# A two-layer graph network: all gathers of layer 0 first, the sums kept in DRAM until their scatters

### What does this kernel compute?

```python
edge_index = jnp.stack([src, dst])            # 50,000 edges, sorted by dst
# layer 0
agg = jax.ops.segment_sum(x[src], dst, num_segments=N)
h = (1.0 + eps) * x + agg
h = h @ W1.T + b1
mean = jnp.mean(h, axis=0)
var = jnp.mean(jnp.square(h - mean), axis=0)
h = gamma * (h - mean) * jax.lax.rsqrt(var + BN_EPS) + beta
out = jax.nn.relu(h) @ W2.T + b2
x = layernorm(x + out)
# layer 1: attention over the same edges, a feed-forward part, three layer norms
```

### What was edited?

All gathers are issued before the first scatter. The buffer of sums shrinks to 12 batches. The sync engine stores each batch of sums (256 KB) to a new DRAM tensor `sums_out`; the scalar queue brings it back into a second buffer of 16 batches (`sums_back`), from which the scatters read. `JOIN_AT` becomes 6, where it was 56. The zeroing of `agg` (50 parts) is issued by the sync engine one part per batch, where its 40 last parts had been issued ahead of the first batch.

```diff
-KEEP = 48
+SUMS = 12
+BACK = 16
-    JOIN_AT = NB - KEEP + 6
+    JOIN_AT = 6
-        sums = sb("l0_sums", [P, KEEP, T, D])
+        sums = sb("l0_sums", [P, SUMS, T, D])
+        sums_back = sb("l0_sums_back", [P, BACK, T, D])
 # gpsimd
-                for i in range(NB + KEEP):
-                    if i < NB:
-                        if i >= S:
-                            pool.wait_ge(total_ready, i - S + 1)
-                        for t in range(T):
-                            gather_rows(pool, rows[:, i % S, t, :], x, ...)
-                    b = i - KEEP
-                    if b == 0:
-                        for n in range(3):
-                            pool.wait_ge(s_zero[n], len(range(n, NZ, 3)) * 16)
-                    if b >= 0:
-                        pool.wait_ge(sums_ready, b + 1)
-                        for t in range(T):
-                            scatter_rows(pool, agg, ..., sums[:, b % KEEP, t, :], ...)
+                for i in range(NB):
+                    if i >= S:
+                        pool.wait_ge(total_ready, i - S + 1)
+                    for t in range(T):
+                        gather_rows(pool, rows[:, i % S, t, :], x, ...)
+                for n in range(3):
+                    pool.wait_ge(s_zero[n], len(range(n, NZ, 3)) * 16)
+                for b in range(NB):
+                    pool.wait_ge(reloaded[b % S], (b // S + 1) * 16)
+                    for t in range(T):
+                        scatter_rows(pool, agg, ..., sums_back[:, b % BACK, t, :], ...)
                     if b >= S - 1:
                         pool.wait_ge(scattered[(b + 1) % S], (b - S + 1) // S * T * 16 + T * 16)
                         pool.sem_inc(batches_in, 1)
 # sync
-                for z in range(z_first, NZ):
-                    zero_part(sp, z)
                 for i in range(NB):
+                    if z_first + i < NZ:
+                        zero_part(sp, z_first + i)
                     sp.wait_ge(sums_ready, i + 1)
                     if i >= S:
                         sp.wait_ge(sided[i % S], i // S * 32)
+                        sp.wait_ge(kept[i % S], i // S * 16)
                     for end, p in enumerate((0, P - 1)):
                         sp.dma_start(side_rows(side, i, end), ...)
+                    sp.dma_start(sums_out[i], sums[:, i % SUMS]).then_inc(kept[i % S], 16)
 # scalar
+                def reload(b):
+                    act.wait_ge(kept[b % S], (b // S + 1) * 16)
+                    if b >= S:
+                        act.wait_ge(reloaded[b % S], b // S * 16)
+                    if b >= BACK:
+                        act.wait_ge(scattered[b % S], (b - BACK) // S * T * 16 + T * 16)
+                    act.dma_start(sums_back[:, b % BACK], sums_out[b]).then_inc(reloaded[b % S], 16)
                 for i in range(NB):
                     act.wait_ge(total_ready, i + 1)
-                    b = i - KEEP
+                    b = i - SUMS
                     if b >= 0:
-                        act.wait_ge(scattered[b % S], (b // S + 1) * T * 16)
+                        act.wait_ge(kept[b % S], (b // S + 1) * 16)
                         act.wait_ge(sided[b % S], (b // S + 1) * 32)
                     act.activation(sums[:, i % SUMS], ...)
+                    if 0 <= b < BACK:
+                        reload(b)
+                for b in range(BACK, NB):
+                    reload(b)
```

More of the change, by code:

```diff
@@ L114, in build @@
     Z_FIRST = min(10, NZ)
-    assert NB > KEEP + 2 * S
+    assert NB > BACK + 2 * S
     agg = nc.dram_tensor("agg", [N, D], F32).ap()
@@ L120, in build @@
     rows_side = nc.dram_tensor("rows_side", [2, NI, D], F32).ap()
+    sums_out = nc.dram_tensor("sums_out", [NB, P, T, D], F32).ap()
     soft_side = nc.dram_tensor("soft_side", [NI, 2 * H], F32).ap()
@@ L424, in build @@
         clear()
-        layer0_sums(nc, sem, NB, NG, N, NI, CI, PI, group, geometry, x, agg, rows_side[0], ident, idx_cols, dst_cols,
+        layer0_sums(nc, sem, NB, NG, N, NI, CI, PI, group, geometry, x, agg, sums_out, rows_side[0], ident, idx_cols, dst_cols,
                     need, same_item, count_item, row_item, zero_part, Z_FIRST, NZ, s_zero, eps1, half, W1T, gamma_col,
@@ L462, in side_rows, with layer0_sums @@
     return view[bass.ds(i, 1), :, end, :]
-def layer0_sums(nc, sem, NB, NG, N, NI, CI, PI, group, geometry, x, agg, side, ident, idx_cols, dst_cols, need,
+def layer0_sums(nc, sem, NB, NG, N, NI, CI, PI, group, geometry, x, agg, sums_out, side, ident, idx_cols, dst_cols, need,
                 same_item, count_item, row_item, zero_part, z_first, NZ, s_zero, eps1, half, W1T, gamma_col, beta_col,
                 bn_scale, bn_shift):
-    JOIN_AT = NB - KEEP + 6
+    JOIN_AT = 6
     with ExitStack() as part:
@@ L504, in layer0_sums @@
         sided = [sem(f"l0_sided{s}") for s in range(S)]
+        kept = [sem(f"l0_kept{s}") for s in range(S)]
+        reloaded = [sem(f"l0_reloaded{s}") for s in range(S)]
         batches_in = sem("l0_batches_in_agg")
@@ L516, in _ @@
                 last_row = pool.to_reg(N - 1)
-                for i in range(NB + KEEP):
-                    if i < NB:
-                        if i >= S:
-                            pool.wait_ge(total_ready, i - S + 1)
-                        for t in range(T):
-                            gather_rows(pool, rows[:, i % S, t, :], x, idx_cols[:, i, 0, t:t + 1].bitcast(U32),
-                                        last_row).then_inc(gathered[i % S], 16)
-                    b = i - KEEP
-                    if b == 0:
-                        for n in range(3):
-                            pool.wait_ge(s_zero[n], len(range(n, NZ, 3)) * 16)
-                    if b >= 0:
-                        pool.wait_ge(sums_ready, b + 1)
-                        for t in range(T):
-                            scatter_rows(pool, agg, idx_cols[:, b, 2, t:t + 1].bitcast(U32), sums[:, b % KEEP, t, :],
-                                         last_row).then_inc(scattered[b % S], 16)
+                for i in range(NB):
+                    if i >= S:
+                        pool.wait_ge(total_ready, i - S + 1)
+                    for t in range(T):
+                        gather_rows(pool, rows[:, i % S, t, :], x, idx_cols[:, i, 0, t:t + 1].bitcast(U32),
+                                    last_row).then_inc(gathered[i % S], 16)
+                for n in range(3):
[3 more added lines that the diff above has]
+                    for t in range(T):
+                        scatter_rows(pool, agg, idx_cols[:, b, 2, t:t + 1].bitcast(U32), sums_back[:, b % BACK, t, :],
+                                     last_row).then_inc(scattered[b % S], 16)
                     if b >= S - 1:
@@ L555, in _ @@
                         sp.wait_ge(sided[i % S], i // S * 32)
+                        sp.wait_ge(kept[i % S], i // S * 16)
                     for end, p in enumerate((0, P - 1)):
-                        sp.dma_start(side_rows(side, i, end), sums[p:p + 1, i % KEEP]).then_inc(sided[i % S], 16)
+                        sp.dma_start(side_rows(side, i, end), sums[p:p + 1, i % SUMS]).then_inc(sided[i % S], 16)
+                    sp.dma_start(sums_out[i], sums[:, i % SUMS]).then_inc(kept[i % S], 16)
                 for s in range(S):
@@ L582, in _ @@
             def _(act):
+                def reload(b):
[5 more added lines that the diff above has]
+                    act.dma_start(sums_back[:, b % BACK], sums_out[b]).then_inc(reloaded[b % S], 16)
                 for i in range(NB):
                     act.wait_ge(total_ready, i + 1)
-                    b = i - KEEP
+                    b = i - SUMS
                     if b >= 0:
-                        act.wait_ge(scattered[b % S], (b // S + 1) * T * 16)
+                        act.wait_ge(kept[b % S], (b // S + 1) * 16)
                         act.wait_ge(sided[b % S], (b // S + 1) * 32)
-                    act.activation(sums[:, i % KEEP], cols(total[:, i % 2]), ACT.Copy).then_inc(sums_ready, 1)
+                    act.activation(sums[:, i % SUMS], cols(total[:, i % 2]), ACT.Copy).then_inc(sums_ready, 1)
+                    if 0 <= b < BACK:
+                        reload(b)
+                for b in range(BACK, NB):
+                    reload(b)
             @block.vector
```

### What does the profiler show before the change?

How to read it: one execution, slowest core, us unless ns; L and a number is a source line. 1 busy time by engine, 2 the same in 40 slices (tenths; PEclk the granted TensorE clock), 3 DMA queues, 4 the chain that set the end, 5 groups by cost and what they waited for, 6 DMA issues and landing times. The chain is left out here.

```text
span 4985.2 us, 79782 instructions
## 1 busy us (share of the span) xinstructions
PE 3959.0 (79%) x20337; PEld 2768.3 (56%) x20337; DVE 2625.0 (53%) x7776; ACT 2217.9 (44%) x4505; POOL 3686.8 (74%) x4373
## 2 busy tenths in 40 slices
PE   1542222466899979899898888884999999999997
PEld 1432222465566658888887778872444444444443
DVE  2110000344799953333333332335899999998997
ACT  0100000000688853222222222222888888888887
POOL 2777777770799987777777777773777777777777
PEclk9655555899999989889889998986999999999999
DMA  7611111799788854333333333432344443434342
GB/s 258 254 49 45 45 44 58 248 331 304 250 287 285 288 177 137 122 123 123 123 123 123 123 123 120 125 102 90 121 136 137 137 135 135 135 135 135 135 136 88
DMA packets 452982, 753.42 MB, mean 151 GB/s; under 512 B 127128, under 2 KB 140020, under 8 KB 452888
## 3 DMA queue, kind: packets, MB, share of 16 engines
q1 hardware_dynamic: 355806, 571.87, 34.6%
q0 software_dynamic: 63168, 117.46, 7.9%
q10 hardware_dynamic: 33914, 62.97, 3.4%
HBM read 504.46 MB, written 259.46 MB: 153 GB/s over the span
## 5 line engine op out<-in xcount | busy, mean ns | idle before, releaser
L818 POOL TENSOR_TENSOR n_norms_root<-n_norms_spread,half 128x12 f32<-128x12 f32 x205 | 467.2, 2279 | 357.4 <-DVE n_norms_spread L808 357.4
L1623 PE MATMUL n_lin_p<-n_hT,Wf_s 128*128 128x512 f32 x1568 | 706.1, 593 | 1.9 <-ACT n_hT L1645 1.9
L1603 PE MATMUL n_lin_p<-n_act_T,Wf_s 128*128 128x512 f32 x1568 | 703.3, 591 | 3.5 <-DVE n_wT L1679 3.5
L1659 ACT ACTIVATE n_act_T<-n_lin_p,bf_col 128x512 f32<-128x512 f32 (+1 forms) x784 | 537.3, 686 | 290.5 <-PE n_lin_p L1623 288.6
L662 PE MATMUL l_total<-l_rows,l_same 128*128 128x128 f32 x784 | 189.2, 418 | 510.5 <-issue 494.2
L446 POOL DMA_INDIRECT l_rows<-in_x,idx_cols x392 | 399.7, 1020 | 197.9 <-issue 197.6
L446 POOL DMA_INDIRECT e_xs<-x,e_idx x392 | 403.4, 1029 | 125.2 <-issue 116.0
L441 POOL DMA_INDIRECT agg<-l_sums,idx_cols x392 | 404.8, 1033 | 119.4 <-issue 117.6
L441 POOL DMA_INDIRECT agg<-e_att,e_idx x392 | 389.7, 994 | 124.7 <-issue 119.1
L1402 POOL DMA_INDIRECT e_xd<-x,e_idx x392 | 392.9, 1002 | 119.6 <-issue 119.6
L662 PEld LDWEIGHTS l_total<-l_rows,l_same 128*128 128x128 f32 x784 | 164.6, 311 | 545.3 <-issue 540.7
(11 more groups left out here) (233 smaller groups left out, 9974.2 us busy)
## 6 DMA issues: line engine op xcount, KB each, us to landing
n_agg<-agg SPq DMA_DIRECT2D x390, 256.0 KB, 3.5
l_x<-in_x SPq DMA_DIRECT2D x195, 256.0 KB, 4.1
l_agg<-agg SPq DMA_DIRECT2D x195, 256.0 KB, 4.0
n_x<-in_x SPq DMA_DIRECT2D x195, 256.0 KB
x<-n_o ACTq DMA_DIRECT2D x195, 256.0 KB
e_x_rows<-x SPq DMA_DIRECT2D x195, 256.0 KB
skipped<-e_skip SPq DMA_DIRECT2D x195, 256.0 KB, 3.4
n_x<-x SPq DMA_DIRECT2D x195, 256.0 KB, 2.7
```

The source lines that it names most:

```text
L818: pool.tensor_tensor(n.root[:, u], n.spread[:, u], by_kind(half), ALU.pow).then_inc(n.root_ready, 1)
L1603: mm = pe.matmul(lin2_p[:, 0:t * p], Wf2_s[:, f, :], act_T[:, ub % 2, f, 0:t * p], start=(f == 0), stop=(f == F - 1))
L1623: pe.matmul(lin1_p[:, f, 0:t * p], Wf1_s[:, f * D:(f + 1) * D], hT[:, ub % S, 0:t * p], start=True, stop=True).then_inc(lin1_ready, 1)
L1659: act.activation(act_T[:, ub % 2, f, 0:t * p], lin1_p[:, f, 0:t * p], ACT.Gelu, bias=bf1_col[:, f:f + 1]).then_inc(gelu_ready, 1)
```

### How fast was the old version?

| what | value |
|---|---|
| median time | 4987.85 us |
| time of the profiled execution | 4986.99 us |
| its span in the trace | 4985.2 us |
| GpSimd: 392 gathers of `x` (layer 0) | 399.7 us busy, 1020 ns each |
| GpSimd: 392 scatters to `agg` (layer 0) | 404.8 us busy, 1033 ns each |
| TensorE: `l_total`, 784 matmul instructions | 189.2 us busy |
| VectorE: `l_h`, 196 groups | 146.8 us busy, 750 ns each |
| `l_x` and `l_agg` reads | 195 of 256 KB each, 4.1 and 4.0 us to landing |

### Did it help?

Change in run time: -2.3%.

The changed kernel takes 4871.72 us (median of four runs, 4870.03 to 4883.89) against 4987.96 us before (median of four, 4985.41 to 4994.66): ratio 0.977, 95% interval 0.9752 to 0.9789, so 116 us less. The forecast was 4,894 us with a range down to 4,878: the direction was right, the size was forecast too small, and the median lies 6 us under the range.

The account below looks back on a forecast made before the run. In layer 0's sums, GpSimd's issues and then DMA-bound reads set the time. Gathers to 597, reads from 637, plus 504 of scatters to 1141, last sum near 1155 instead of 1251: about 95 us saved, 4,894 us, range 4,878 to 4,918.

Parts of the forecast that it names:

- Where the time went: Layer 0's sums: gathers first let joins go early, node reads begin near 637 us, 270 us earlier; about 95 us saved.
- The end is the later of two chains: Layer 0's sums: after the joins, reads follow the scatters at 18 groups per 50 us where 28 were possible.
- What paces the reads: Node reads before the change: bound by the DMA engines, share 0.98, 28 groups per 50 us.
- The round trip is hidden: 98 stores beside gathers keep their pace; 98 reloads, worth 4.5 group reads per 50 us, still fit: 22.5 against 28.
- The pace of the loaded scatters: 368 scatters behind the joins, beside reads: 1.37 us each, 504 us from 637, ending at 1141.
- The tail: After the last scatter: six groups remain, 6 x 1.7 = 10 us; last sum near 1155 instead of 1251.
- The route to a slower kernel: Scatters beside reads and reloads slow to 1.65 us each, end moves by 103 us, about 4,997 us; slower chance 0.03.

### Why was the prediction right in its direction and too small in its size?

**Where the time went: right.** The forecast said that the node reads start as soon as the joins are in, that the joins could come some 270 us earlier, and that the scatters then hide the reads. The reads began at 644.2 us instead of 908.1, and the 118 us between the last scatter and the last group's `h` shrank to 6.4 (1128.2 to 1134.6). That the reads start before most of the scatters, and so no longer follow them, is the main cause of the measured 116 us, and it was shown by taking it alone away: with the joins put back behind batch 56 and the rest of the change kept, the kernel took 4984.8 us, as before the change (4987.2). The separate order of gathers and scatters has no worth of its own; its worth is that the joins, which need every gathered batch, can go out before most of the scatters.

**The end is the later of two chains: right.** With the joins behind batch 30 the reads began 123 us later than in the changed kernel and the time was 4868.5 us, no longer than the change's 4871.7. The reads need some 345 us from their start (342.5 before, 347 with the joins at 56). So the reads have over 100 us of slack now, and what bounds the stage is GpSimd's 791 indirect DMAs alone, from 81 to 1128 us.

**What paces the reads: wrong, without effect on the time.** The forecast called the reads bound by the DMA engines, from a share of 0.98. In the kernel before a group went out every 1.76 us with scatters beside the reads (share 0.97, 329 GB/s) and every 1.74 us without them (0.90, 295 GB/s); the sync engine, which issues the reads, waited only 2.8 us in 344 us for a free buffer. With reloads on the scalar queue beside full reads (the kernel whose joins went out after batch 30) the DMA engines moved up to 383 GB/s, and a group took 1.84 us. So the DMA engines had room, and the reloads hardly displaced the reads. Some 1.1 us of a group's time passed between its read of `x` and the next read of `agg`, and with the engines 0.51 busy a group still took 1.46 us: most of the pace is the sync engine's own issuing. This is read from traces and not tested by a run.

**The round trip is hidden: right.** Gathers kept their pace beside the stores, 123 in 160 us both before and after. With the stores and reloads left out, so that most scatters send another batch's sums, the kernel took 4875.5 us against 4871.7, though its scatters had to start 6.8 us later; so the round trip costs 3 to 4 us at most.

**The pace of the loaded scatters: wrong, some 13 us.** This is the term that was mis-sized. The forecast priced all 368 scatters behind the joins at 1.37 us, from a stretch of the kernel before with the DMA engines 0.98 busy, and so had the last one at 1141. Part of this was arithmetic: the row has 37 scatters in 50 us, which is 1.35 us each and not 1.37, 7 us over 368 scatters. Measured were 1.336 us each ((1127.23 - 642.42) / 363), and 28 scatters (seven batches), not the forecast's 24, lay ahead of the joins, which only shifts 5 us from one term to the other (start at 642.4 and not 637). On the 364 that remain, 1.37 - 1.336 makes 12 us; the last scatter ended at 1128.2. The premise that a full DMA load sets the price fell too: with the joins behind batch 30 the engines were 0.99 busy from 765 to 1125 us and a scatter took 1.341 us, while the kernel before took 1.384 ((1131.91 - 906.30) / 163) at 0.97. What makes that difference was not found; the measured pace beside reads lies between 1.33 and 1.38 in the six traces and does not follow the DMA share.

**The tail: wrong, some 8 us.** Forecast were 14 us from the last scatter (1141) to the last `h` (1155), of which six groups of 1.7 us make 10; the other 4 have no source. Five groups remained, and of those only the `agg` half: the sync queue's last five issues are reads of `agg` with no read of `x` between them, because `x` is read four groups ahead. They took 6.4 us, with DMA engines 0.34 busy in that stretch.

The two misses point the same way, 12 + 8 = 20 us, and the last `h` came at 1134.6 instead of 1155. A range with its lower end 16 us under the forecast left no room for both. The route to a slower kernel, scatters at 1.65 us beside reads and reloads, did not open: no trace has a mean above 1.39.

**The zeroing's new place was left out of the sum.** It costs nothing as made, but the small buffer of 12 batches needs it: with the zeros issued ahead of the first batch GpSimd stalled for 22.85 us and the kernel took 4893.8 us.

### What carries over to other kernels?

When a stage has a long stretch that leaves the DMA engines idle and then a stretch of transfers that waits for one late event, look for what that event really needs and reorder so that it comes early; spilling 25 MB through DRAM into the idle stretch cost nothing measurable here. Once two chains overlap, the gain stops at the longer one: here the start of the reads could move by 123 us without any effect. Size a pace from a stretch with the load that the new one will have, and a tail from what is really left at its start, halves of groups included. And before a stretch is called bound by the DMA engines because their share is near 1, look at whether the engine that issues the transfers ever waited: here it hardly did, and a second queue could move more beside it.

### What did the runs show of the hardware?

- The reads of 256 KB from one queue, as this kernel issues them, did not reach what the DMA engines can move. With reads alone (1132 to 1251 us before the change) they moved 295 GB/s at a share of 0.90; with scatters beside them 329 at 0.97; with scatters and reloads, in the kernel whose joins went out after batch 30, 372 at 1.03, with 28 groups read in those 50 us; and 415 GB/s at 1.02 where the zeroing ran beside gathers. So "bound by the DMA engines" in the forecast was too strong: a share near 1 left room for the reloads. The Trainium skill, HBM Reference, section "Specifications (TRN2)", gives about 358 GB/s per core where two cores share a domain, and about 425 GB/s for a core that streams alone. These traces, of a core that runs alone, agree: they pass the first number and stay under the second.
- Scatters kept issuing every 1.33 to 1.38 us beside 256 KB reads, with the DMA engines 0.77 to 1.00 busy (1.29 us with them 0.17 busy, 870 to 896 us of the kernel before), and GpSimd was not held up by their landing. The Trainium skill, DMA: Bandwidth & Descriptors, section "SWDGE vs HWDGE vs iDMA", states that each DMA engine holds 16 internal queues, that software-made and hardware-made descriptors go to different ones, and that the engine takes them in turn; the nearly kept pace agrees with that.
- TensorE's mean granted clock in the reads' stretch was 0.93 of full speed before and 0.69 after, that is, more of the time at the lower level of 1.2 GHz, while it waited longer for VectorE's `h` between groups (199 us in all against 138). One Gram matmul instruction took 373 ns on average instead of 301. The end of the stage did not wait for it: in the last 6 us the clock was 0.99, and from the last `h` to the reading of the Gram matrix there were 1.3 us (1134.63 to 1135.96) against 1.9 before (1250.57 to 1252.46).
